# A fused graph-attention and mixture-of-experts kernel: the second expert layer computed with tokens on the partitions

**Profiler page.** The page is one execution under the profiler, slowest core; times in us unless marked ns, Lnnn a source line. Parts: engine busy times, 40 slices in busy tenths (PEclk is TensorE's granted clock), DMA queues, the critical chain, the costliest instruction groups (busy, mean ns, idle before and its releaser), DMA issues.

```text
span 487.3 us, 8895 instructions
## 1 busy us (share of the span) xinstructions
PE 380.5 (78%) x1968; PEld 276.3 (57%) x1968; DVE 293.8 (60%) x1336; ACT 283.1 (58%) x666; POOL 293.4 (60%) x317
## 2 busy tenths in 40 slices
PE   4766879776869999999999988799999999970000
PEld 3444757554656767667666645466578888860000
DVE  4778788889675976866756555432322333336891
ACT  2778465667677676866774432344445566654551
POOL 6223577775372277777777777777777743343561
PEclk9989597999889999999999988999999999995555
DMA  6785833322864453464664473579867798908992
GB/s 185 216 295 200 262 97 93 94 92 83 265 199 120 151 164 120 163 194 144 185 207 115 119 273 114 167 269 265 287 184 200 223 274 234 283 30 246 356 366 72
DMA packets 84516, 92.65 MB, mean 190 GB/s; under 512 B 8792, under 2 KB 64256, under 8 KB 84464
## 3 DMA queue, kind: packets, MB, share of 16 engines
q1 hardware_dynamic: 76048, 74.69, 50.9%
q0 software_dynamic: 8416, 17.38, 10.0%
HBM read 62.30 MB, written 29.75 MB: 189 GB/s over the span
## 4 chain that ended last, share of the span: by engine, by line
PE 56%; DVE 24%; DMA 5%; issue 5%; ACT 4%; POOL 1%; SPq 1%; ACTq 1%; DVEq 0%; POOLq 0%
PE bank L1178 22%; PE bank L1163 7%; PE bank L1167 4%; PE bank L1169 4%; PE bank L1170 4%; DVE x_all L1016 3%; DMA y_buf<-y_dram 3%; PE bank L1189 3%; PE bank L1148 3%; DVE upto L685 2%; DVE stats L863 1%; DMA x_all<-in_x_dram 1%; DVE x_all L841 1%; PE bank L1102 1%; DVE xe L835 1%
## 5 line engine op out<-in xcount | busy, mean ns | idle before, releaser
L437 POOL DMA_INDIRECT y_dram<-y_sb,dest x135 | 129.6, 960 | 70.7 <-issue 34.1
L468 POOL DMA_INDIRECT rows_dram<-pay,row_i x128 | 124.7, 974 | 63.3 <-issue 36.6
L593 ACT ACTIVATE act_h<-bank,b_cols 128x512 f32<-128x512 f32 (+2 forms) x212 | 110.7, 531 | 78.6 <-PE bank L1170 45.1
L1178 PE MATMUL bank<-act_h,w_now 128*128 128x512 f32 (+2 forms) x424 | 146.6, 447 | 7.2 <-DVE yT L962 7.1
L1178 PEld LDWEIGHTS bank<-act_h,w_now 128*128 128x128 f32 x424 | 71.4, 192 | 26.0 <-issue 9.6
L970 DVE COPY y_sb<-bank 128x512 f32<-128x512 f32 (+2 forms) x53 | 26.3, 497 | 52.2 <-PE bank L1189 52.2
L1167 PE MATMUL bank<-xT_hi,w_now 128*128 128x512 f32 x100 | 50.1, 501 | 9.1 <-issue 8.2
L962 DVE TENSOR_SCALAR yT<-bank,b_cols 128x512 f32<-128x512 f32 (+2 forms) x53 | 29.5, 557 | 41.3 <-PE bank L1178 38.6
L1163 PE MATMUL bank<-xT,w_small 128*128 128x128 f32 (+1 forms) x224 | 49.8, 320 | 2.3 <-ACT act_h L593 2.2
L1169 PE MATMUL bank<-xT_lo,w_now 128*128 128x512 f32 x100 | 40.4, 404 | 0.4 <-DVE xT_lo L943 0.2
L1170 PE MATMUL bank<-xT_hi,w_now 128*128 128x512 f32 x100 | 40.3, 403 | 0.0
(11 more groups left out here) (155 smaller groups left out, 705.5 us busy)
## 6 DMA issues: line engine op xcount, KB each, us to landing
w_now<-in_L_ffn_W_dram SPq DMA_DIRECT2D x53, 256.0 KB, 4.5
w_now<-w_dram SPq DMA_DIRECT2D x25, 512.0 KB, 4.1
y_buf<-y_dram SPq DMA_DIRECT2D x16, 512.0 KB, 5.2
w_small<-in_L_ffn_W_dram SPq DMA_DIRECT2D x28, 256.0 KB, 3.8
xg<-rows_dram SPq DMA_DIRECT2D x25, 260.0 KB
x_all<-in_x_dram SPq DMA_DIRECT2D x16, 256.0 KB, 4.5
adj_ring<-in_adj_dram SPq DMA_DIRECT2D x16, 256.0 KB, 4.0
w_dram<-y_sb SPq DMA_DIRECT2D x8, 512.0 KB, 4.3
```

The lines of the kernel that those rows point to most:

```text
L437: pool.indirect_dma_start(y_dram, bass.IndirectOffsetOnAxis(ap=dest[:, q % DESTS, t:t + 1], axis=0), y_sb[:, q % YS, t, :], None).then_inc ...
L468: pool.indirect_dma_start(rows_dram, bass.IndirectOffsetOnAxis(ap=row_i[:, k, j * G + g:j * G + g + 1], axis=0), pay[:, j % SLOTS, g, :], ...
L593: act.activation(act_h[:, i % 2, c, 0:rows_of(i)], bank[5 + c % 2][:, 0:rows_of(i)], ACT.Gelu, bias=column(b1_cols, which_expert, c)).then ...
L1178: pe.matmul(bank[out_bank(q)][:, 0:rows_of(q)], w2_now[:, q % W2S, c * P:(c + 1) * P], act_h[:, q % 2, c, 0:rows_of(q)], start=c == 0, sto ...
```

**Old kernel.**

- median time: 491.0 us
- the profiled execution: its time, its span: 489.0 us, 487.3 us
- mean granted TensorE clock: 0.915
- TensorE matmul busy: 380.5 us (78%)
- TensorE weight load busy (overlaps matmul): 276.3 us (57%)
- VectorE busy: 293.8 us (60%)
- ScalarE busy: 283.1 us (58%)
- GpSimd busy: 293.4 us (60%)
- shares of the chain of waits: PE 56%, VectorE 24%, DMA 5%, issue 5%, ScalarE 4%, GpSimd 1%
- TensorE busy, 210 to 270 us: 57.88 of 60 us
- TensorE busy, 270 to 330 us: 53.17 of 60 us
- TensorE busy, 330 to 380 us: 49.92 of 50 us
- GpSimd busy, 330 to 380 us: 38.07 of 50 us

**Task.**

```python
# x = x + elu(attention(layernorm(x), adj, W, a)), then:
xf = layernorm(x).reshape(-1, D)                      # 8192 tokens, D = 128
gate_logits = xf @ Wg + bg
top_w, top_i = jax.lax.top_k(gate_logits, 2)
top_w = jax.nn.softmax(top_w, axis=-1)
w_dense = jnp.sum(jax.nn.one_hot(top_i, E) * top_w[..., None], axis=1)
for e in range(E):                                    # E = 8, H = 512
    h = jax.nn.gelu(xf @ W1[e] + b1[e], approximate=False)
    out = out + w_dense[:, e:e + 1] * (h @ W2[e] + b2[e])
x = x + out
```

**Change tried.**

`down` swaps its operands: a 128 x 128 tile of activations (hidden chunk by tokens) is the stationary operand and W2's chunk (128 columns) moves. The result has tokens on the partitions. A unit of 512 rows so has 16 matmuls of 128 columns in place of 4 of 512 columns, one of 256 rows has 8 in place of 4, and one of 128 rows has 4 as before. The transposes (`back_turn`) and the separate bias pass are gone; `copy_y` adds the bias while it copies, from a table of b2 that is broadcast to all partitions by one 512 KB DMA at the start. The result alternates between two PSUM banks (7 and 4), and `down` of a unit waits for the copy of the unit before the previous one. The output order, sizes and scatters stay as they were.

```diff
--- before.py
+++ after.py
@@ -94,9 +94,9 @@
         w2_now = sb("w2_now", [P, W2S, H])
-        b_rows = sb("b_rows", [E * C + E, P])
+        b_rows = sb("b_rows", [E * C, P])
         b1_cols = sb("b1_cols", [P, E, C])
-        b2_cols = sb("b2_cols", [P, E])
+        b2_all = sb("b2_all", [P, E, D])
@@ -196,12 +196,11 @@
         dest = sb("dest", [P, DESTS, TILES], I32)
-        yT = sb("yT", [P, 2, QUAD])
...
         adj_in = [sem(f"adj_in{i}") for i in range(RING)]
-        const_in, bias_in = sem("const_in"), sem("bias_in")
+        const_in, bias_in, bias2_in = sem("const_in"), sem("bias_in"), sem("bias2_in")
         w_in = [sem(f"w_in{i}") for i in range(WR)]
@@ -233,7 +232,7 @@
         pre_done, gelu_done, out_done = sem("pre_done"), sem("gelu_done"), sem("out_done")
-        yT_copied, y_done, y_copied = sem("yT_copied"), sem("y_done"), sem("y_copied")
+        y_copied = sem("y_copied")
         scattered = [sem(f"scattered{i}") for i in range(YS)]
@@ -286,7 +285,7 @@
-            return 0 if q >= FULL and q % 2 else 7
+            return 7 if q % 2 == 0 else 4
@@ -327,7 +326,8 @@
                     sp.dma_start(b_rows[0:E * C, :], b1.rearrange("e (c p) -> (e c) p", p=P)).then_inc(bias_in, 16)
-                    sp.dma_start(b_rows[E * C:E * C + E, :], b2).then_inc(bias_in, 16)
+                    sp.dma_start(b2_all[:].rearrange("p e d -> p (e d)"), b2.rearrange("e d -> (e d)").partition_broadcast(P)
+                                 ).then_inc(bias2_in, 16)
                 if t == 2:
@@ -487,8 +487,7 @@
             act.wait_ge(bias_done, 1)
-            act.activation(b1_cols[:].rearrange("p e c -> p (e c)"), bank[7][:, 0:E * C], ACT.Copy)
-            act.activation(b2_cols[:], bank[7][:, E * C:E * C + E], ACT.Copy).then_inc(bias_copied, 1)
+            act.activation(b1_cols[:].rearrange("p e c -> p (e c)"), bank[7][:, 0:E * C], ACT.Copy).then_inc(bias_copied, 1)
@@ -589,7 +588,7 @@
                 act.wait_ge(pre_done, i * C + c + 1)
-                wait(act, out_done, (i - 2) * C + c + 1)
+                wait(act, out_done, (i - 1) * C)
                 act.activation(act_h[:, i % 2, c, 0:rows_of(i)], bank[5 + c % 2][:, 0:rows_of(i)], ACT.Gelu, bias=column(b1_cols, which_expert, c)
@@ -950,46 +949,39 @@
-            def add_bias(q):
+            def copy_y(q):
                 if q < 0:
...
                 of_expert = dve.snap(regs[register_of(q)], min_val=0, max_val=E - 1)
+                n = tiles(q)
                 dve.wait_ge(out_done, (q + 1) * C)
-                wait(dve, y_done, q - 1)
-                dve.tensor_scalar(yT[:, q % 2, 0:rows_of(q)], bank[out_bank(q)][:, 0:rows_of(q)], b2_cols[:, bass.ds(of_expert, 1)], None, ALU.add
-                                  ).then_inc(yT_copied, 1)
-
-            def copy_y(q):
-                if q < 0:
-                    return
-                dve.wait_ge(y_done, q + 1)
                 wait(dve, scattered[q % YS], landed(q - YS))
-                dve.tensor_copy(flat(y_sb[:, q % YS, 0:tiles(q)]), bank[4][:, 0:rows_of(q)]).then_inc(y_copied, 1)
-
+                dve.tensor_tensor(y_sb[:, q % YS, 0:n], bank[out_bank(q)][:, 0:rows_of(q)].rearrange("p (t d) -> p t d", d=D),
+                                  b2_all[:, bass.ds(of_expert, 1), :].to_broadcast([P, n, D]), ALU.add).then_inc(y_copied, 1)
+
+            dve.wait_ge(bias2_in, 16)
             find_dest(0)
...
                 n = group_ending(t - 5)
-                add_bias(i - 2)
+                copy_y(i - 2)
                 front(t, (0,))
...
                 turned_low(i + 1)
-                copy_y(i - 2)
                 find_dest(i + 1)
...
                 scale_mask(t - 2)
-                add_bias(following - 2)
+                copy_y(following - 2)
                 elu_low(t - 3)
...
                 turned_low(following + 1)
-                copy_y(following - 2)
                 find_dest(following + 1)
@@ -1030,8 +1021,8 @@
             pe.matmul(bank[1][:, 128:128 + D + 1], centre[:], w_gat_s[:], start=True, stop=True).then_inc(wc_done, 1)
-            pe.wait_ge(bias_in, 32)
-            pe.transpose(bank[7][:, 0:E * C + E], b_rows[:], ident[0:E * C + E, 0:E * C + E]).then_inc(bias_done, 1)
+            pe.wait_ge(bias_in, 16)
+            pe.transpose(bank[7][:, 0:E * C], b_rows[:], ident[0:E * C, 0:E * C]).then_inc(bias_done, 1)
@@ -1169,25 +1160,22 @@
-            def down(q, c):
+            def down(q, quarter):
+
                 if not 0 <= q < NQ:
                     return
-                wait(pe, yT_copied, q if out_bank(q) == out_bank(q - 1) else q - 1)
+                n = tiles(q)
+                first_one = quarter * n
+                wait(pe, y_copied, q - 1)
+                if q == 1:
+                    pe.wait_ge(x2T_copied, ZONE - 4)
                 pe.wait_ge(w2_here[q % W2S], q // W2S * 16 + 16)
-                pe.wait_ge(gelu_done, q * C + c + 1)
-                pe.matmul(bank[out_bank(q)][:, 0:rows_of(q)], w2_now[:, q % W2S, c * P:(c + 1) * P], act_h[:, q % 2, c, 0:rows_of(q)],
-                          start=c == 0, stop=c == C - 1).then_inc(out_done, 1)
-
-            def back_turn(q):
-                if not 0 <= q < NQ:
-                    return
-                pe.wait_ge(yT_copied, q + 1)
-                wait(pe, y_copied, q)
-                if q == 0:
-                    pe.wait_ge(x2T_copied, ZONE - 4)
-                for t in range(tiles(q)):
-                    last = pe.transpose(bank[4][:, t * P:(t + 1) * P], yT[:, q % 2, t * P:(t + 1) * P], ident[:])
-                last.then_inc(y_done, 1)
+                pe.wait_ge(gelu_done, q * C + min(first_one + n, C))
+                for k in range(first_one, first_one + n):
+                    t, c = divmod(k, C)
+                    last = pe.matmul(bank[out_bank(q)][:, t * D:(t + 1) * D], act_h[:, q % 2, c, t * P:(t + 1) * P],
+                                     w2_now[:, q % W2S, c * P:(c + 1) * P], start=c == 0, stop=c == C - 1)
+                last.then_inc(out_done, 1)
@@ -1200,7 +1188,6 @@
                 down(i - 1, 1)
-                back_turn(i - 2)
                 up(i, 3)
@@ -1213,7 +1200,6 @@
                 down(i, 1)
-                back_turn(following - 2)
                 features(t - 1)
@@ -1221,14 +1207,13 @@
-            for i in range(AFTER, NQ + 2):
+            for i in range(AFTER, NQ + 1):
                 up(i, 0)
...
                 down(i - 1, 1)
-                back_turn(i - 2)
                 up(i, 3)
```

**Predicted.** The prediction took TensorE to bound the expert stage, busy nearly all of 160 to 425 us. Its terms, 15 - 4.5 + 4 + 2 - 5, gave about 11 us less: 480 us, between 472 and 492.

**Outcome.** The edit saved 2.6% of the run time.

The changed kernel takes 476.6 us (median of 4 runs, 475.9 to 477.1) where the kernel before takes 489.9 us in runs beside it; the ratio is 0.974, with a 95% interval of 0.970 to 0.979. The profiled execution took 476.5 us, with a span of 474.5 us.

What follows compares the result with a forecast made beforehand.

Steps and rivals of the forecast that it cites:

- The transposes: Expert stage, TensorE: removing the result's transposes saves 0.44 us per 512-row unit, 15 us over 25, 21 and 7 units.
- More and shorter matmuls: Second layer on TensorE: 32 short passes cost 0.16 us more per 512-row unit; 4.5 us added in all.
- warning of 0.14 us per pass in long sequences: Second layer: weight loads not hidden in runs of 16, 0.14 not 0.11 us, adding 25 us: 503 us; slower by over 1%, 0.12.
- The wait for the only bank: TensorE waits 7.1 us for the bias pass that frees the only output bank; two banks save 4 us.
- The start: Start of the kernel: the bias broadcast costs under 1 us.
- What GpSimd holds up: GpSimd, near its limit from 330 to 380 us, and ScalarE's Gelu in 128-row units hold back 5 us of gain.
- The VectorE term: Attention stage: one VectorE pass of some 0.7 us replaces two of 0.75 and 0.69, saving 2 us.
- the end (under 1 us): Last unit's end: loses a transpose and a copy, saving under 1 us.

**Why the prediction was right, and which of its terms were not.**

The forecast was 480 us, between 472 and 492, faster by over 1%: some 11 us less than before. The kernel takes 476.6 us, 13.3 us less than the 489.9 us of the kernel before beside it. The direction and the leading cause were right. Two terms of the sum were off by about half, the transposes too large and the stalls too small, and they offset each other in part: that the total came so close is partly luck.

**The main cause**, with about half of the gain, is TensorE's own time for the 135 transposes of the result. In the swapped kernel with a single output bank (477.7 us), the same transposes put back as work that nobody waits for raised the time by 7.9 us, to 485.6. These two were timed on different chips; set against the kernel before beside each, the difference is 7.0 us by the medians and 5.5 by the ratios. It shows best in the late units, where TensorE sets the pace: from the first transpose of unit 22 to that of unit 52 the kernel before takes 104.0 us, the one with the idle transposes 103.9, the same kernel without them 98.1, and the changed kernel 97.9. The other half of the gain lies ahead of unit 22. There the kernel before stands still in three units; one VectorE pass in place of two, and the second output bank, each remove most of that, and their gains overlap.

**The transposes: right in price, too large in total.** The prediction counted 0.44 us per 512-row unit and 15 us in all, and took off 5 us for what GpSimd and ScalarE hold up. In the free-running units the price is exact: 7.24 us per unit with idle transposes against 6.81 without. In all they are worth 5.5 to 7.9 us, where the prediction had 10 after that deduction. The count of 25 full units was the error. Twenty-two of them come before unit 22, where TensorE waits for others as well: from unit 3 to unit 22 the idle transposes should cost 8.4 us and cost 1.9 in the traces, for the waits for VectorE, for rows and for ScalarE became shorter. Sixteen units are interleaved with the attention batches, and there ScalarE sets part of the pace. Between its Gelu operations it must switch function tables for the exponentials. ScalarE's timeline in the kernel after:

```profile
195.09 1.28 ACT L602 ACT_TABLE_LOAD   x1
196.38 0.30 ACT L500 ACTIVATE log_var<-mv,eps 128x8 f32<-128x8 f32 x1
...
197.61 1.28 ACT L592 ACT_TABLE_LOAD   x1
198.91 1.27 ACT L592 ACTIVATE act_h<-bank,b_cols 128x512 f32<-128x512 f32 x2
```

The two loads and the exponentials between them hold back the next Gelu until 198.9 us. TensorE, which needs the bank that this Gelu frees, stands still for 1.18 us at that spot, until 199.69; in the kernel before it was 0.85 us. The waits put down to "issue" from 130 to 340 us rose from 8.2 to 10.2 us in all, so part of what TensorE saves it waits there. No run changed ScalarE's work, so ScalarE's share of the missing gain isn't shown. The Trainium skill, page "ScalarE activation tables: per-element evaluation and per-set limits", section "What a function is on this engine", gives 1283 ns for one table load, and the trace agrees with 1.28 us.

**More and shorter matmuls: right per unit.** The prediction gave 0.16 us more per 512-row unit. The chain of waits shows 3.56 against 3.44 us, 0.12 more; its 4.5 us in all weren't measured alone. Its warning of 0.14 us per pass in long sequences (503 us), a price for which it named no row, didn't come true: sixteen passes in a row keep 0.111 us each, with weight loads of 194 ns mean beside them. The Trainium skill, "TensorE: Matmul & The Clock Gate", section "Step-by-step: what each phase is for", says that the next tile's weights load while the current matmul runs; the trace agrees.

**The wait for the only bank: right in kind, too small, and not the bank's alone.** The prediction counted 4 of 7.1 us. What it missed is the order of VectorE's work. The kernel before has three late units where VectorE does 4 to 5 us of small routing operations between copying one unit's result and taking the next one's, and that copy itself waits for the transposes. The chain of waits of the kernel before shows it:

```profile
281.47 0.45 PE bank L1189 x4
281.92 0.02 issue
281.94 0.69 DVE y_sb L970
282.63 0.08 DVE ends L888
...
286.29 0.18 DVE at L913
...
286.75 0.76 DVE yT L962
287.51 0.04 issue
287.56 1.12 PE bank L1178 x2
```

TensorE stands still for 1.9, 1.9 and 3.0 us there. Behind the first two stalls its granted clock falls, to 0.59 in one stretch and 0.72 in the other, about half speed for some 3 us each. Two banks alone (from unit 17 on), with all else as before, brought the time to 482.2 us, 7.7 us less, and one stall of 1.8 us was left. The swap alone, with one bank, brought 477.7 us, and only about 1 us was left for the bank (477.7 to 476.6, not separated by the runs). In that kernel the three stalls are shorter, 4.0 us together, and the clock doesn't fall behind them. They stay short (2.3 us) with idle transposes put back, so it isn't the transposes' time but VectorE's waiting for them that made the stalls long. Either of the two removes most of what the stalls cost, so their gains don't add up.

**The start: under-counted.** "Under 1 us" for the broadcast was too little. With its 512 KB among the first loads, x of a later batch is issued at 25.68 us instead of 23.99, the first unit starts 1.2 us late and the fourth 2.6 us. With the broadcast issued later, x is issued at 24.06 us again, the first unit started at 127.9 us and the kernel took 475.0 us. The traces of all seven kernels bear it out: in the four with the broadcast at the start the first unit starts at 128.5 to 129.7 us, in the other three at 127.3 to 127.9. In time this is 1.6 us by the medians, within the spread of the runs.

**What GpSimd holds up: rightly expected, but in another place.** The prediction took off 5 us for GpSimd, which it saw near its limit from 330 to 380 us, and ScalarE. The loss came earlier, at the last batches' rows. Units 20 to 22 give back 5.5 us. TensorE reaches unit 21 before its rows are in DRAM, waits 3.0 us, and runs at the lower clock for 6 us after that. The stretches of the kernel after (us, busy us and instructions of each engine, granted clock, DMA share, GB/s) show it:

```profile
306.00:309.80 3.80, 0.81 (x9) 0.62 (x7) 0.00 (x0) 0.73 (x2) 2.88 (x3) 0.89 0.59 168
309.80:316.00 6.20, 6.20 (x24) 5.62 (x25) 0.82 (x2) 1.96 (x3) 4.73 (x5) 0.51 0.98 327
316.00:320.00 4.00, 4.00 (x31) 3.72 (x31) 0.69 (x1) 1.39 (x3) 2.94 (x4) 1.00 1.03 336
```

With one unit of result scatters moved behind the rows, the stretch from unit 16 to unit 22 was 5.4 us shorter (42.4 against 47.8), and still the kernel took 477.3 us. TensorE then waited for VectorE in the 128-row units, and VectorE for scatters to land. GpSimd issues a scatter every 1.26 us (0.96 and a gap of 0.30) almost without a break from 262 to 390 us, in the kernel before as in the kernel after, so a faster TensorE comes too early to its rows there, or to results that haven't landed. In the kernel after, VectorE waits 12.6 us for landed scatters from 340 us on, but TensorE doesn't yet wait for VectorE there.

**The VectorE term (2 us) and the end (under 1 us)** weren't measured alone. From the start of the last unit to the end of the span it is 57.6 us before and 57.1 us after.

**What to carry to other kernels.**

If a result must come out with rows on the partitions, make the rows' operand the stationary one: here a new 128 x 128 stationary tile for every 128 columns cost 0.12 us in 3.5, and the transposes that it saved 0.44 us. Multiply such a saving by the units in which TensorE itself sets the pace, not by all of them. Before adding the gain of a second buffer to that of a shorter chain, ask whether both remove the same stall, and which queue (here GpSimd's scatters) a faster engine will meet next.

**What the runs showed of the hardware.**

A stall doesn't always lower TensorE's clock. In the kernel before, a stall of 1.85 us was followed by 0.59 in the next 4 us, and one of 3.05 us by 1.00. In the swapped kernel with one bank a wait of 2.1 us that ended at 306.8 us was also followed by 1.00; in the changed kernel one of 3.0 us was followed by 0.51 for 6 us. Where it came, the lower clock cost about as much as the stall itself: 0.59 over 4 us is 1.6 us lost, 0.51 over 6.2 us is 3.0. Whether it comes could not be told from the length of the stall.
